# Attention and expert kernel: ScalarE's order of evictions, the high part of head 0 and weight splits in the opening

## The diff under test

ScalarE executes the same instructions in another order. The eviction of value block 0 goes ahead of the third split of query and key weights; the evictions of blocks 1 and 2 go ahead of the two splits of the second value group; and of these two splits the second goes behind head 0's high part. No other engine's program is changed.

```diff
--- before.py
+++ after.py
@@ -798,13 +798,13 @@
                 act.wait_ge(h_dve, half + 1)
                 copy(h_hi[:, :, tok], h_f[:, :, tok]).then_inc(hhi_done, 1)
             split_qk(1)
+            v_copy(0)
             split_qk(2)
-            v_copy(0)
-            for c in range(C):
-                split_v(1, c)
             v_copy(1)
             v_copy(2)
+            split_v(1, 0)
             rot_high(0)
+            split_v(1, 1)
             v_copy(3)
             split_o(0)
             load_table(1, ACT.Exp)
```

## The computation

```python
mod = (_silu(L0_c) @ L0_wmod).reshape(4, 6, 1, -1)
sa, ca, ga, sb, cb, gb = ...            # ga and gb are kept away from zero
h = _layernorm(x) * (1 + ca) + sa       # x: (4, 512, 256)
q, k, v = (einsum('bim,mhd->bhid', h, w) for w in (wq, wk, wv))   # 16 heads of 128
s = einsum('bhid,bhjd->bhij', rope(q) * mult, rope(k) * mult)     # causal mask
x = x + ga * einsum('bhid,hdm->bim', softmax(s) @ v, wo)
h = _layernorm(x) * (1 + cb) + sb
x = x + gb * moe(h)                     # 32 experts of width 96, the best 8, silu(gate) * up
```

## Baseline

| what | us |
|---|---|
| median of 3 runs | 206.34 (206.1 to 207.06) |
| span of the profiled execution, slowest core (core 5) | 204.1 |
| spans of the eight cores | 201.1 to 204.1 |
| TensorE matmul busy | 190.6 (93%) |
| ScalarE busy | 134.9 (66%) |
| VectorE busy | 134.3 (66%) |
| GpSimd busy | 133.0 (65%) |
| DMA of `raw_v`, issue to landing, median of 4 | 10.6 |

### Its profile

How to read it: one execution, slowest core, us unless ns; L and a number is a source line. 1 busy time by engine, 2 the same in 40 slices (tenths; PEclk the granted TensorE clock), 3 DMA queues, 4 the chain that set the end, 5 groups by cost and what they waited for, 6 DMA issues and landing times.

```text
span 204.1 us, 3649 instructions; the slowest of 8 cores (201.1 to 204.1 us)
## 1 busy us (share of the span) xinstructions
PE 190.6 (93%) x1189; PEld 169.3 (83%) x1189; DVE 134.3 (66%) x328; ACT 134.9 (66%) x296; POOL 133.0 (65%) x88
## 2 busy tenths in 40 slices
PE   7299889999999999999999999997997899999993
PEld 2068758889989898799999999876997899999992
DVE  2679599777875787676678779666592453443544
ACT  2571669798798899788779886636744656464230
POOL 0064627799979999996797971432595976795000
PEclk9979999999999999999999999999999999999999
DMA  5999940789603006008600000000058376520001
GB/s 149 242 316 328 314 187 4 175 254 310 140 0 103 3 0 189 22 2 200 212 3 0 2 0 3 0 0 0 3 160 196 111 222 160 163 77 0 3 0 51
DMA packets 6498, 21.96 MB, mean 108 GB/s; under 512 B 848, under 2 KB 1360, under 8 KB 6480
## 3 DMA queue, kind: packets, MB, share of 16 engines
q1 hardware_dynamic: 6480, 21.73, 37.0%
HBM read 21.46 MB, written 0.26 MB: 106 GB/s over the span
## 4 chain that ended last, share of the span: by engine, by line
PE 60%; POOL 12%; DMA 11%; ACT 6%; DVE 4%; issue 3%; SPq 3%; ACTq 0%; DVEq 0%; POOLq 0%
PE PS L428 16%; PE PS L429 14%; PE PS L430 14%; DMA raw_v<-wv 7%; PE PS L511 7%; PE PS L497 4%; POOL rot_lo L1193 4%; POOL gu_lo L1193 4%; DMA raw_d<-wd 3%; PE PS L644 2%; POOL rot_f L1220 2%; PE PS L524 2%; POOL qk_lo L1193 1%; POOL v_lo L1193 1%; ACT rot_hi L682 1%
## 5 line engine op out<-in xcount | busy, mean ns | idle before, releaser
L1193 POOL TENSOR_TENSOR gu_lo<-raw_gu,gu_hi 128x768 fp32r<-128x768 f32 x16 | 29.3, 1845 | 4.0 <-DVE h_lo L1109 2.8
L1193 POOL TENSOR_TENSOR rot_lo<-rot_f,rot_hi 128x768 fp32r<-128x768 f32 x14 | 25.8, 1844 | 9.3 <-ACT rot_hi L682 9.3
L1160 DVE SCALAR_TENSOR_TENSOR hv<-PS,w_tok,sil 128x96 f32<-128x96 f32 x64 | 15.7, 312 | 24.2 <-PE PS L430 19.5
L1220 POOL TENSOR_TENSOR rot_f<-cosx,sinx 128x768 f32<-128x768 f32 x14 | 28.1, 2010 | 3.7 <-DVE sinx L983 3.7
L979 DVE TENSOR_TENSOR cosx<-PS,rope_sb 128x768 f32<-128x768 f32 x16 | 15.3, 957 | 16.5 <-PE PS L430 16.5
L752 ACT ACTIVATE prob<-PS,negmax 128x256 f32<-128x256 f32 (+1 forms) x31 | 17.7, 574 | 11.7 <-DVE negmax L990 11.7
L1193 POOL TENSOR_TENSOR qk_lo<-raw_qk,qk_hi 128x512 fp32r<-128x512 f32 x16 | 21.5, 1346 | 3.4 <-ACT qk_hi L682 3.3
L428 PE MATMUL PS<-gu_hi,h_hi 128*128 128x384 f32 x64 | 22.0, 344 | 0.4 <-DVE h_lo L1109 0.4
L428 PE MATMUL PS<-h_hi,qk_hi 128*128 128x512 f32 (+1 forms) x64 | 21.9, 342 | 0.5 <-DVE sinx L983 0.2
L430 PE MATMUL PS<-gu_hi,h_lo 128*128 128x384 f32 x64 | 21.7, 338 | 0.0
L429 PE MATMUL PS<-gu_lo,h_hi 128*128 128x384 f32 x64 | 21.6, 338 | 0.0
(11 more groups left out here) (133 smaller groups left out, 554.3 us busy)
## 6 DMA issues: line engine op xcount, KB each, us to landing
raw_gu<-wgu SPq DMA_DIRECT2D x8, 768.0 KB, 7.2
raw_qk<-wqk SPq DMA_DIRECT2D x8, 512.0 KB, 5.1
raw_d<-wd SPq DMA_DIRECT2D x8, 384.0 KB, 6.7
raw_v<-wv SPq DMA_DIRECT2D x4, 512.0 KB, 10.6
raw_o<-wo SPq DMA_DIRECT2D x4, 512.0 KB, 11.2
wcols_sb<-wcols SPq DMA_DIRECT2D x2, 512.0 KB, 9.9
rope_sb<-rope SPq DMA_DIRECT2D x1, 768.0 KB, 13.7
xn<-x SPq DMA_DIRECT2D x2, 256.0 KB, 4.1
```

The lines of the kernel that those rows point to most:

```text
L1160: last = nc.vector.scalar_tensor_tensor(hv[:, s % HV, cols], up[:, cols], w_tok[:, t, g * GE + e:g * GE + e + 1], sil[:, s % SIL, cols], A ...
L1193: return nc.gpsimd.tensor_tensor(dst, src, hi.bitcast(F32), ALU.subtract)
L1220: nc.gpsimd.tensor_tensor(rot_f[:, :], cosx[:, :], sinx[:, :], ALU.add).then_inc(rotated, 1)
```

## Measured

Change in run time: -0.35%.

| | us |
|---|---|
| before, median of 22 runs | 206.36 |
| changed, median of 22 runs | 205.66 |
| ratio, changed to before | 0.9965, 95% interval 0.9948 to 0.9982 |

The changed kernel is 0.7 us faster. The forecast was 206.0 us. In two of the 22 runs of the changed kernel (223.59 and 227.84 us) some cores showed a much lower granted TensorE clock than the others; such runs are in the medians but not in the ratios. The profiled execution is a single one and not a typical one: its slowest core took 204.4 us, against 204.1 us in the trace before. So the spans of these two executions don't show the gain; the stretch that the change touches does.

What follows compares the result with a forecast made beforehand. The prediction took ScalarE's in-order queue to hold the slowest core, with 1.2 us to gain there, but cores 1 and 4 to set the end: 206.34 - 0.3 is about 206.0 us, range 205.0 to 206.7 us.

Steps and rivals of the forecast that it cites:

- the high part is held by ScalarE's queue on core 5: Head 0's high part, behind one value split and two evictions, could start 1.4 us earlier; 1.2 us should reach the tensor engine.
- the second split behind the high part makes no new wait: Second value split comes near 24.1 us; its value block follows head 0's scores, so no new wait is expected.
- The case in which this split moves the rope of head 1 by 0.6 us: Strongest slower case: on late-starting cores the split delays its low part, value block and head 1's rope, giving 206.9 us.
- core 1 gains nothing: On core 1 the high part waited for VectorE's rotated sum, not ScalarE, so the change removes nothing; it took 203.8 us.
- cores 1 and 4 set the end: With core 5 down to about 202.9 us, cores 1 (203.8) and 4 (204.0) limit the gain to 0.1 to 0.3 us.
- a larger gain: Case in which the late cores also lose their waits for evictions, giving 205.1 us.
- The concern that late cores without a queue wait limit the gain: Cores like core 1, whose high part does not wait for ScalarE, set the end: 0.1 to 0.3 us gained, not 1.2 us.

## Review

### Why the prediction was right, and where it went wrong

The main cause of the gain is a shorter way from head 0's rope to head 1's rope. Between the starts of head 1's and head 2's projections TensorE took 6.59 us before (mean of eight cores, 6.00 to 7.13) and 6.01 us after (5.98 to 6.04), with no wait for the rope left at head 2's projection. That is 0.58 us of TensorE's time, against 0.7 us measured (205.66 against 206.36 us, ratio 0.9965, interval 0.9948 to 0.9982; 0.9966 when measured again). That time in this place reaches the end was shown by the reverse: with the high part made three times in the changed kernel TensorE's interval was 1.40 us longer and the kernel 1.48 us slower. The way is shorter for two reasons of about equal size: head 0's high part no longer stands behind ScalarE's queue (0.34 us in the mean of the cores), and VectorE's rotated sum and low part are held up less by GpSimd (0.39 us). The forecast had only the first.

**That the high part is held by ScalarE's queue on core 5: right.** The forecast was 1.4 us at the high part and 1.2 us at TensorE. The high part started 1.60 us after the rotated sum before and 0.03 us after it in the changed kernel, 1.57 us less; TensorE's interval on that core fell from 7.13 to 6.03 us, by 1.10 us.

**That the second split behind the high part makes no new wait: right.** TensorE's interval is within 5.98 and 6.04 us on all cores after the change. The case in which this split moves the rope of head 1 by 0.6 us, with 206.9 us, did not come.

**That core 1 gains nothing: right.** Its interval was 6.00 us before and 6.02 us after.

**That cores 1 and 4 set the end, so that only 0.1 to 0.3 us are gained: here the sum went wrong.** The forecast gave the last cores 0.3 us at most; 0.7 us was measured. Two steps failed. The first is that core 4 was taken to have no wait to lose, like core 1, on which the high part waited for the rotated sum itself. Its TensorE interval was 7.02 us before and 6.02 us after, a gain of 1.00 us, and cores 0 and 7 gained as much. The queue wait on these three was only 0.32 to 0.44 us. The rest was in a row that the forecast had not read: head 0's low part on VectorE lasted 1.88 to 2.00 us on these cores, against 0.96 us alone, as GpSimd was then making the low parts of the second group of value weights. The change moves these: they come behind the evictions of blocks 1 and 2, and the second behind the high part, and VectorE's low part takes 1.14 to 1.22 us. Of the 0.73 us by which VectorE's stretch between the two ropes shortened, 0.34 us is ScalarE's queue and 0.39 us such waits for GpSimd. With GpSimd's second low part merely held back, and ScalarE's order untouched, TensorE's interval fell to 6.23 us and the mean of the cores' spans by 0.28 us (202.17 against 202.45 us, good to about 0.2 us).

The second failed step is that one execution's order of the cores was taken for that of all. In the trace before, core 1 at 203.8 us would still have set the end with core 4's gain put in, and 0.3 us would have been the right sum for that one execution. But the slowest core changes from run to run: in 22 runs of the kernel before that were made beside the second measurement core 1 was the slowest in none and each other core in at least one. So the time moves with what the cores gain on the whole: the mean of their spans fell by 0.44 us there (202.56 to 202.12 us). That the range held the time is owed to its width: it reached down to 205.0 us for a larger gain by a way that was not the one found, as the waits that went were for GpSimd more than for evictions.

The Trainium skill, page "SBUF — State Buffer", section "Who interferes with whom", says that a VectorE instruction with two SBUF inputs contends with a GpSimd instruction that reads SBUF, that the port pair which they share is an exclusive lock, and that the order of issue decides which of them blocks. This case's traces agree but for the last 0.15 us of the wait: with GpSimd's part begun 0.16 us earlier, a rotated sum of two SBUF inputs took 1.94 us in place of 0.96 us and ended 0.81 us after GpSimd did, not 0.96 us; and where VectorE's rotated sum and low part had begun first and took their own 0.96 us, it was GpSimd's pair that took 3.33 us in place of 2.55 us.

**Which part carries it.** Moving the first eviction alone brought nothing (1.0011, 0.9986 to 1.0036) and left TensorE's interval at 6.51 us; this was on the one chip on which no part of the change brought a clear gain. Moving the three evictions alone took TensorE's interval to 6.02 us, where the whole change has 6.01 us, and the mean of the cores' spans down by 0.51 us (201.94 against 202.45 us); the whole change took that mean down by 0.44 us on another chip (202.12 against 202.56 us). The second split alone gave an interval of 6.26 us and 0.20 us in that mean, no more than its uncertainty. Thus the places of the evictions of blocks 1 and 2 are what matters most in TensorE's interval. For the time of the slowest core this is not shown: with the evictions alone its ratio was 0.9988.

**What stays open.** The ratio of the slowest core was 0.9988 (0.9976 to 0.9999) with the evictions alone and 0.9966 (0.9948 to 0.9983) with the whole change, on different chips; the intervals touch, and why a nearly equal gain of the mean core gave 0.2 us on one chip and 0.7 us on the other in the slowest of eight is not settled; chance is not ruled out. The concern that late cores without a queue wait limit the gain may be a part of it. Also, on one chip the granted clock was down to 0.81 around 24 to 32 us on some cores; there the partial kernels had ratios from 0.9993 to 1.003 with stretches as short as elsewhere, and that of the second split alone, 1.003 (1.0007 to 1.0053), is a loss that nothing here explains. The whole change was not run on that chip.

### What to carry to other kernels

An in-order queue is not only a delay for what stands in it: the place of a copy sets when its consumers on other engines start, and so what they run beside. Before summing up a reordering, read the duration of each instruction on the path against its duration alone, on all cores and not on the slowest one only; one that lasts twice as long as its like is a wait that no idle column shows. And a gain on the slowest core of one execution is worth what the other cores gain too, as another of them can be the slowest in the next run.

### What was not expected of the hardware

- VectorE's sums and differences of 128 x 768 float32 elements from two SBUF tensors took 0.96 us alone and up to 2.04 us beside GpSimd; the rope products, which read PSUM and one SBUF tensor, stayed at 0.94 to 0.96 us beside the same GpSimd work.
- With both orders of the start, the one that came second was held until shortly before the other ended: VectorE's low part by up to 1.04 us, GpSimd's pair by 0.78 us (3.33 against 2.55 us). A rotated sum that began second ended 0.81 us after GpSimd, 0.15 us sooner than if it had waited for the very end (0.96 us).
- Two of the three chips granted TensorE a clock of 1.00 from 24 to 32 us in all profiled executions. The other granted 0.81 in parts of that time on some cores, in pairs: with the evictions alone, cores 0 and 1 had 1.00 throughout, cores 2 and 3 0.89, and cores 4 to 7 0.81 to 0.83. The kernel before took 207.74 us there, with a mean granted clock of 0.978, against 205.61 and 205.97 us with 0.987 and 0.986 on the others.
